# A Mamba block and a quantised FFN on one core: the scan rebuilt on single batches, its drives made by matmuls and handed over by halves of the channels

## The chip, the core and the metric

The kernel runs on one core of one Trainium2 chip. Its engines are TensorE (PE, with PEld for its weight loads), VectorE (DVE), ScalarE (ACT), GpSimd (POOL) and SyncE (SP, which here only issues DMAs). The metric is the device time of one launch in microseconds. Each engine carries out its own instructions strictly in the order of the program and waits on semaphores that others raise.

## What is computed

Four sequences of 256 tokens; `x` is 4x256x256, the context `ctx` 4x256x128. A selective state-space layer over the context is gated by the normalised `x` and added to it; then an FFN with ternary weights and 8-bit activations is added.

```
xc    = causal conv of 4 taps over in_proj_w @ ctx            # 256 channels
u     = silu(xc + conv_b);  x_dbl = x_proj_w @ u              # 8 + 16 + 16 rows
delta = softplus(dt_proj_w @ x_dbl[:8] + dt_proj_b)           # 256 channels
state = state * exp(delta_t * A) + (delta_t * u_t) * B_t      # 256 channels x 16 states, over 256 tokens
y_t   = sum over the 16 states of state * C_t
x     = x + (y + D * u) * silu(layernorm(x))
h     = layernorm(x), rounded per token to 8 bits
v     = silu(h @ gate_w' + gate_b) * (h @ val_w' + val_b)     # hidden 1024, weights rounded to -1, 0, 1 times their mean size
x     = x + (v rounded per token to 8 bits) @ out_w' + out_b
```

All of it is in float32, except that the rounded activations and the ternary weights, which bf16 holds exactly, are multiplied in bf16.

## The kernel before, in words

The four sequences are worked in two groups (`G`) of two (`BG`), so that a row holds 512 tokens (`W`). Channels lie on partitions, in two halves (`EH`). For each of 16 states and each half there is one **step** (`i` of 64): ACT writes the decay `exp(delta * A)` of 510 columns into one of three PSUM tiles (L653), POOL multiplies `du = delta * u` with the row of B, spread over the partitions by a DMA, into `drive` in SBUF (L491, 1024 columns, both halves at once), DVE scans 512 columns (L898), the scan is weighed with C and four transposes by TensorE, which start nothing and so accumulate, add the result up in `ysum` in PSUM (L1156). For 22 of the 32 states DVE weighs (L908), with a row of C that TensorE spreads from three bf16 parts into the PSUM tile `cwide` (L1177); for the ten states in `POOL_C` POOL weighs (L501) with a row that a DMA has spread.

Softplus takes `|x|`, `exp`, `relu` and `ln` on ACT and five more operations on DVE (L877 to L883; for the second group POOL does some of them), then the steps of the first group begin. The FFN of the first group is placed between the steps of the second, by tables of step numbers (`PE_GATE`, `DVE_VAL` and so on), and uses the two PSUM banks `work`; the FFN of the second group comes after the last scan and uses six banks. A token tile has 128 tokens; it has a gate and a value product of two times 512 columns, each of which is two bf16 matmuls (L1242) and one bf16 matmul of 9 rows for the bias (L1249), then DVE's product, row maximum and scales, ACT's rounding, eight transposes (L1067) and eight matmuls for the output (L1282). There are four token tiles in a group.

One loop on DVE shows how the pieces stand:

```
for i in range(G * UNITS):
    scan(i)
    if i and not on_pool(i - 1):
        weigh(i - 1)
    ...
    if i in DVE_VAL:
        ffn_value(0, DVE_VAL.index(i), 0)
...
weigh(2 * UNITS - 1)
gate_and_add(1)
```

## Time and profile before

| what | us |
|---|---|
| device time, median of 2 runs (lowest, highest) | 226.63 (225.03, 228.24) |
| device time of the profiled execution | 227.54 |
| its span, first to last instruction | 225.5 |
| busy: PE, DVE, POOL, ACT | 149.1, 186.8, 136.0, 129.2 |
| mean granted clock of TensorE | 0.803 |

Busy time is summed over the instructions of an engine; where matmuls overlap in the pipeline it counts them once. The profiled execution is 2.0 us longer than its span: what lies around the first and last instruction.

### The profile page before, as it was taken

To read this page: it belongs to the slowest core of one execution; us is meant where nothing else is said; L and a number is where in the kernel's file an instruction comes from. 1 tells how busy PE (TensorE), PEld (TensorE's weight loads), DVE (VectorE), ACT (ScalarE), POOL (GpSimd) and SP (SyncE) were. 2 spreads that over 40 slices of the span, in tenths; PEclk is the share of its full clock that TensorE was granted. 3 is DMA by queue.
4 is the path that set the end of the run, shared out by engine and by line. 5 is a ranking of instruction groups with operands and counts; after the bars stand their busy time and mean duration, and the time that the engine had idled before them with its cause. 6 is when DMAs were issued, how large, how long until landed. Compare 5 with 4: busy or idle time off the path is not lost.

```text
span 225.5 us, 2395 instructions
## 1 busy us (share of the span) xinstructions
PE 149.1 (66%) x696; PEld 93.2 (41%) x706; DVE 186.8 (83%) x284; ACT 129.2 (57%) x197; POOL 136.0 (60%) x132
## 2 busy tenths in 40 slices
PE   7982089643969196149631677925976766899983
PEld 5430054243636096039620533514435255334552
DVE  2789999998079999999999958797869998838661
ACT  2578674336585996166340768726499015376772
POOL 5036399778900999687685999999139302691000
PEclk9995558988585769758785596995589969999999
DMA  4994925051300132003002403223000000000002
GB/s 124 249 334 166 347 68 189 4 188 44 140 13 0 49 92 95 1 0 141 0 0 74 159 3 134 55 90 140 23 1 3 23 0 0 0 28 0 23 23 70
DMA packets 12689, 17.44 MB, mean 77 GB/s; under 512 B 3468, under 2 KB 9012, under 8 KB 12678
## 3 DMA queue, kind: packets, MB, share of 16 engines
q1 hardware_dynamic: 12678, 17.30, 23.5%
q8 instruction: 5, 0.08, 0.2%
q14 instruction: 6, 0.05, 0.1%
HBM read 16.11 MB, written 1.19 MB: 77 GB/s over the span
## 4 chain that ended last, share of the span: by engine, by line
DVE 20%; PE 15%; ACT 8%; issue 6%; POOL 5%; another core or an unknown queue 1%; DVEq 0%; POOLq 0%; ACTq 0%
DVE state L898 3%; DVE wstate L908 3%; PE work L1242 2%; PE work L1282 2%; DVE gam L981 2%; DVE xhat L825 2%; PE decay L1067 2%; DVE pool_state L898 2%; DVE wstage L976 2%; ACT gT L722 2%; POOL drive L491 2%; ACT decay L653 2%; ACT wstage L703 1%; PE work L1249 1%; PE decay L1242 1%
## 5 line engine op out<-in xcount | busy, mean ns | idle before, releaser
L491 POOL TENSOR_TENSOR drive<-du,b_wide 128x1024 f32<-128x1024 f32 x31 | 73.2, 2376 | 4.3 <-DVE du L889 2.5
L653 ACT ACTIVATE decay<-delta,aneg 128x510 f32<-128x510 f32 x64 | 42.9, 684 | 46.0 <-DVE state L898 23.7
L898 DVE TENSOR_TENSOR_SCAN state<-decay,drive 128x512 f32<-128x512 f32 x44 | 52.4, 1208 | 1.0 <-issue 1.0
L1156 PE MATMUL ysum<-ident,wstate 128*128 128x128 f32 x176 | 33.1, 333 | 11.5 <-DVE wstate L908 11.5
L908 DVE TENSOR_TENSOR wstate<-state,cwide 128x512 f32<-128x512 f32 x44 | 29.1, 663 | 12.2 <-issue 11.8
L1156 PEld LDWEIGHTS ysum<-ident,wstate 128*128 128x128 f32 x176 | 26.4, 173 | 18.6 <-DVE wstate L908 14.0
L501 POOL TENSOR_TENSOR pool_wstate<-pool_state,c_wide 128x1024 f32<-128x1024 f32 x10 | 23.6, 2362 | 11.2 <-PE ysum L1156 8.5
L898 DVE TENSOR_TENSOR_SCAN pool_state<-decay,drive 128x512 f32<-128x512 f32 x20 | 24.3, 1214 | 0.3 <-ACT decay L653 0.3
L1067 PE MATMUL work<-ident,wstage 128*128 128x128 f32 x80 | 14.1, 329 | 11.8 <-ACT ternary L677 8.1
L1067 PEld LDWEIGHTS work<-ident,wstage 128*128 128x128 f32 x80 | 11.7, 172 | 13.1 <-ACT ternary L677 8.5
L1177 PE MATMUL cwide<-cparts,sel 128*128 128x512 bf16 x17 | 8.2, 483 | 13.4 <-DVE wstate L908 13.4
L1242 PE MATMUL work<-ternary,qT 128*128 128x512 bf16 x43 | 15.4, 443 | 1.5 <-DVE wstage L976 0.9
L1156 PE MATMUL ysum<-ident,pool_wstate 128*128 128x128 f32 x80 | 13.8, 331 | 1.8 <-POOL pool_wstate L501 1.7
L716 ACT ACTIVATE wstage<-wstage,gam 128x512 f32<-128x512 f32 x16 | 10.6, 716 | 6.1 <-DVE gam L984 6.1
L1156 PEld LDWEIGHTS ysum<-ident,pool_wstate 128*128 128x128 f32 x80 | 12.3, 175 | 2.8 <-POOL pool_wstate L501 2.0
L509 POOL TENSOR_TENSOR xhat<-xhat,x_in 128x1024 f32<-128x1024 f32 (+1 forms) x2 | 3.6, 1816 | 16.0 <-DVE xhat L926 12.5
L976 DVE SCALAR_TENSOR_TENSOR wstage<-work,gam,wstage 128x512 f32<-128x512 f32 x12 | 8.7, 745 | 4.8 <-ACT wstage L703 3.4
L1067 PE MATMUL work<-ident,xhat 128*128 128x128 f32 x24 | 6.0, 410 | 9.5 <-ACT xhat L689 5.8
L1156 PE MATMUL ysum<-ident,skip 128*128 128x128 f32 x16 | 3.1, 355 | 13.0 <-DVE ctxT L842 10.9
L1177 PEld LDWEIGHTS cwide<-cparts,sel 128*128 128x128 bf16 x22 | 2.5, 112 | 20.5 <-DVE wstate L908 17.5
L981 DVE TENSOR_REDUCE gam<-wstage 128x1 f32<-128x1024 f32 x8 | 9.8, 1220 | 0.3
L1119 PE MATMUL work<-ctxT,wtapT 128*128 128x512 f32 x16 | 9.6, 710 | 0.0
(180 smaller groups left out, 298.8 us busy)
## 6 DMA issues: line engine op xcount, KB each, us to landing
b_wide<-bc_rows SPq DMA_DIRECT2D x16, 512.0 KB, 4.2
c_wide<-bc_rows SPq DMA_DIRECT2D x10, 256.0 KB, 3.4
x_in<-in_x SPq DMA_DIRECT2D x2, 512.0 KB, 4.5
wstage<-in_L_ffn_gate_w SPq DMA_DIRECT2D x1, 1024.0 KB, 7.2
wstage<-in_L_ffn_val_w SPq DMA_DIRECT2D x1, 1024.0 KB, 9.7
wstage<-in_L_ffn_out_w SPq DMA_DIRECT2D x1, 1024.0 KB, 9.3
ctx_in<-in_ctx SPq DMA_DIRECT2D x2, 256.0 KB, 3.9
out<-wtap SPq DMA_DIRECT2D x4, 128.0 KB, 1.7
```

Of the source, the lines that this page charges most:

```text
L491: nc.gpsimd.tensor_tensor(drive[:, m % NDR], du[:, m // NS], rows.unsqueeze(1).to_broadcast([P, EH, W]), ALU.mult).then_inc(s_drive, 1)
L501: nc.gpsimd.tensor_tensor(pool_wstate[:], pool_state[:, k % NPS], c_wide[:, k % 2].unsqueeze(1).to_broadcast([P, EH, W]), ALU.mult).then_i ...
L653: nc.scalar.activation(v[:, :, 1:L], d[:, :, 1:L], ACT.Exp, scale=aneg[:, eh, n:n + 1]).then_inc(s_decay, 1)
L716: nc.scalar.activation(v, v, ACT.Copy, bias=MAGIC, scale=gam[:, 6, t:t + 1]).then_inc(s_gq, 1)
L898: nc.vector.tensor_tensor_scan(dst, decay[i % ND][:], drive[:, i // EH % NDR, i % EH], 0.0, ALU.mult, ALU.add).then_inc(s_scan, 1)
L908: nc.vector.tensor_tensor(wstate[:, rank(i) % NWS], state[:, rank(i) % NST], cwide[:], ALU.mult).then_inc(s_wst, 1)
L976: release(nc.vector.scalar_tensor_tensor(v, bank[:], gam[:, 3, t:t + 1], v, ALU.mult, ALU.mult), name)
L981: link(nc.vector.tensor_reduce(gam[:, 5, t:t + 1], gv[:, t], axis=AX.X, op=ALU.max, apply_absolute_value=True))
L1067: return nc.tensor.matmul(dst, lhsT=src, rhs=ident[0:src.shape[0], 0:src.shape[0]], start=True, stop=True, is_transpose=True, **flags)
L1156: last = nc.tensor.matmul(ysum[:, k, eh * P:(eh + 1) * P], lhsT=src[:, k * P:(k + 1) * P], rhs=ident[:], start=start and k % LB == 0, stop ...
L1177: nc.tensor.matmul(cwide[:], lhsT=sel[:, m % NS], rhs=cparts[:, m // NS], start=True, stop=True).then_inc(s_cwide, 1)
L1242: nc.tensor.matmul(bank[:], lhsT=qT[:, d, t * P:(t + 1) * P], rhs=wT[:, d, cols], start=d == 0, stop=False)
```

## The change

The program is written anew. The four sequences are worked one by one, and a **unit** (`k` of 32, eight to a sequence) is a pair of states of one sequence, so that 512 columns are two states of 256 tokens. Drives, decays, scans, weighing and sums of a unit are handed over by halves of the channels.

- **Drives** come from TensorE. `delta` and `u` are transposed (`dT`, `uT`), DVE multiplies them into `duT` (tokens on partitions), POOL makes for each unit the matrix `diagB`, four 128x128 blocks with B on the diagonal, from `bt` with one affine select of 512 columns (`diagonals`), and four float32 matmuls of 256 columns multiply the two into one of two PSUM tiles `drive` (`drives`).
- **Decays** are four ACT operations of 255 columns a unit, into SBUF, six units deep.
- **Weighing** is done by POOL alone, twice 512 columns a unit, with rows of C that a DMA spreads; `sums` transposes as before, eight to a unit, three units (`LAG`) behind.
- **Softplus** is one table function of ACT. The rows of `dt_proj_w @ x_proj_w` are multiplied once (`wd`), so `delta` comes from `u` by four float32 matmuls of 256 columns a sequence. The skip `D * u` is four float32 matmuls of 128 columns with a diagonal of D.
- **FFN**: the bias product has one row, in float32, of 512 columns, where it had nine rows in bf16. The first three sequences are placed in the loop, and the last comes behind it. POOL rounds the hidden values and the weights, which ACT did.
- Every engine runs its own loop over `k` and tables of `k` say where it puts the rest. An engine can be at another `k` than the others.

```diff
-NDR = 4
-ND = 3
-NPS = 2
-NB = 2
-NBB = 3
-NST = 3
-NWS = 4
-UNITS = NS * EH
...
-POOL_C = (2, 5, 8, 13, 17, 19, 21, 24, 26, 28)
-POOL_WAIT, SUM_WAIT = 3, 6
...
+PAIR = 2
+UB = NS // PAIR
+UNITS = B * UB
+UW = EH * PAIR * L
+NDEC, NSTATE, NWST, NDIAG = 6, 3, 3, 3
+CPU = 2
+NCW = 4
+LAG = 3
...
+PE_WSUM, PE_ROWS, PE_SKIP = 10, (12, 12, 12, 13, 16, 18), (2, 10, 18, 26)
+PE_Q, PE_GATE = (14, 22, 30, 38), ((15, 23, 31, 39), (15, 24, 32, 40))
+PE_VAL = ((15, 23, 31, 39), (16, 25, 32, 40))
...
+        drive = [pb(f"drive{i}", [P, EH, PAIR, L]) for i in range(2)]
+        ysum = [pb(f"ysum{i}", [P, LB, DI]) for i in range(2)]
...
+            def pre_delta(b):
+
+                name = f"pre{b}"
+                t = work_tile(name)
+                for ho in range(EH):
+                    for eh in range(EH):
+                        wait_u(b, eh)
+                        last = nc.tensor.matmul(t[:, ho * L:(ho + 1) * L], lhsT=wdT[:, eh, ho * P:(ho + 1) * P],
+                                                rhs=u[:, b, eh], start=eh == 0, stop=eh == EH - 1)
+                fill(last, name)
...
+            def drives(k):
+
+                b, j = divmod(k, UB)
+                if j == 0:
+                    wait_read(pe, f"dT{b}")
+                pe.wait_ge(s_diag, k + 1)
+                if k >= 2:
+                    pe.wait_ge(s_scan, EH * (k - 1))
...
+                for eh in range(EH):
+                    for tt in range(LB):
+                        last = nc.tensor.matmul(drive[k % 2][:, eh, :, tt * P:(tt + 1) * P],
+                                                lhsT=duT[:, b % 2, tt, eh * P:(eh + 1) * P],
+                                                rhs=diagB[:, k % NDIAG, tt], start=True, stop=True)
+                    last.then_inc(s_drive, 1)
...
+            def sums(k):
+
+                b = k // UB
+                for eh in range(EH):
+                    pe.wait_ge(s_wst, EH * k + eh + 1)
+                    for n in range(PAIR):
+                        for tt in range(LB):
+                            o = n * L + tt * P
+                            last = turn(ysum[b % 2][:, tt, eh * P:(eh + 1) * P], wst[:, k % NWST, eh, o:o + P],
+                                        start=False, skip_group_check=True)
+                last.then_inc(s_ysum, 1)
...
+            def ffn_products(b, tt, kind):
...
+                for c in range(CH):
+                    name = f"{kind}{b}{tt}{c}"
+                    t = work_tile(name)
+                    cols = slice(c * BANK, (c + 1) * BANK)
+                    for d in range(2):
+                        nc.tensor.matmul(t, lhsT=qT[:, b % 2, d, tt * P:(tt + 1) * P], rhs=(gwT, vwT)[m][:, d, cols],
+                                         start=d == 0, stop=False)
+                    fill(nc.tensor.matmul(t, lhsT=rs[:, b % 2, tt * P:(tt + 1) * P], rhs=bw[m][:, cols],
+                                          start=False, stop=True), name)
...
+            for k in range(END):
+                if k < UNITS:
+                    drives(k)
+                for b in now(k, PE_SKIP):
+                    skips(b)
...
+                if LAG <= k < UNITS + LAG:
+                    sums(k - LAG)
...
-                    nc.gpsimd.tensor_tensor(drive[:, m % NDR], du[:, m // NS],
-                                            rows.unsqueeze(1).to_broadcast([P, EH, W]), ALU.mult).then_inc(s_drive, 1)
...
+            def diagonals(k):
+
+                b, j = divmod(k, UB)
+                if j == 0:
+                    wait_read(pool, f"pj{b}")
+                if k >= NDIAG:
+                    pool.wait_ge(s_drive, EH * (k - NDIAG + 1))
+                cols = bt[:, b, j].rearrange("p t n -> p (t n)").unsqueeze(2).to_broadcast([P, LB * PAIR, P])
+                nc.gpsimd.affine_select(out=diagB[:, k % NDIAG].rearrange("p t n l -> p (t n) l"), in_=cols,
+                                        compare_op=ALU.is_equal, fill=0.0, base=0, pattern=[[0, LB * PAIR], [-1, P]],
+                                        channel_multiplier=1).then_inc(s_diag, 1)
...
+            def weigh(k):
+
+                c = k // CPU
+                pool.wait_ge(s_cload[c % NCW], 16 * (c // NCW + 1))
+                if k >= NWST:
+                    pool.wait_ge(s_ysum, k - NWST + 1)
+                o = k % CPU * PAIR
+                rows = c_wide[:, c % NCW, o:o + PAIR].rearrange("p n l -> p (n l)")
...
+                    pool.wait_ge(s_scan, EH * k + eh + 1)
+                    nc.gpsimd.tensor_tensor(wst[:, k % NWST, eh], state[:, k % NSTATE, eh], rows,
+                                            ALU.mult).then_inc(s_wst, 1)
...
-                link(nc.scalar.activation(mag[:, eh], t[:], ACT.Abs, bias=dtb[:, eh:eh + 1]))
-                nc.scalar.activation(mag[:, eh], mag[:, eh], ACT.Exp, scale=-1.0).then_inc(s_expln, 1)
-                release(nc.scalar.activation(pre[:, eh], t[:], ACT.Relu, bias=dtb[:, eh:eh + 1]), f"pre{g}{eh}")
-                act.wait_ge(s_expln, 2 * (EH * g + eh) + 1)
-                nc.scalar.activation(lnw[:, eh], mag[:, eh], ACT.Ln, bias=1.0).then_inc(s_expln, 1)
...
+                for eh in range(EH):
+                    last = nc.scalar.activation(delta[:, b, eh], t[:, eh * L:(eh + 1) * L], ACT.Softplus,
+                                                bias=dtb[:, eh:eh + 1])
+                release(last, f"pre{b}")
...
-                nc.scalar.activation(v[:, :, 1:L], d[:, :, 1:L], ACT.Exp,
-                                     scale=aneg[:, eh, n:n + 1]).then_inc(s_decay, 1)
...
+                if i >= NDEC:
+                    act.wait_ge(s_scan, EH * (i - NDEC + 1))
+                for eh in range(EH):
+                    for n in range(PAIR):
+                        col = j * PAIR + n
+                        last = nc.scalar.activation(decay[:, i % NDEC, eh, n, 1:L], delta[:, b, eh, 1:L], ACT.Exp,
+                                                    scale=aneg[:, eh, col:col + 1])
+                    last.then_inc(s_decay, 1)
...
+            def scan(k):
+
+                if k >= NSTATE:
+                    dve.wait_ge(s_wst, EH * (k - NSTATE + 1))
+                for eh in range(EH):
+                    dve.wait_ge(s_decay, EH * k + eh + 1)
+                    dve.wait_ge(s_drive, EH * k + eh + 1)
+                    nc.vector.tensor_tensor_scan(state[:, k % NSTATE, eh],
+                                                 decay[:, k % NDEC, eh].rearrange("p n l -> p (n l)"),
+                                                 drive[k % 2][:, eh].rearrange("p n l -> p (n l)"), 0.0,
+                                                 ALU.mult, ALU.add).then_inc(s_scan, 1)
...
+            def du_turned(b):
+
+                if b:
+                    wait_read(dve, f"uT{b}")
+                if b >= 2:
+                    dve.wait_ge(s_drive, EH * UB * (b - 1))
+                t = wait_full(dve, f"dT{b}")
+                release(nc.vector.tensor_tensor(duT[:, b % 2].rearrange("p t e -> p (t e)"), t,
+                                                uT[:].rearrange("p t e -> p (t e)"), ALU.mult), f"dT{b}")
...
-                nc.vector.tensor_tensor(wstate[:, rank(i) % NWS], state[:, rank(i) % NST], cwide[:],
-                                        ALU.mult).then_inc(s_wst, 1)
...
+            def normalise(b):
+
+                t0, t1 = b * LB, (b + 1) * LB
+                dve.wait_ge(s_rstd, b + 1)
...
```

TensorE, before: from the middle of the second group, where the FFN of the first is done. `ysum` takes the sums, `work` the products.

```order
L1177 MATMUL cwide<-cparts,sel 128x512
L1156 MATMUL ysum<-ident,wstate 128x128 x8
L1156 MATMUL ysum<-ident,pool_wstate 128x128 x8
L1156 MATMUL ysum<-ident,wstate 128x128 x4
L1242 MATMUL work1<-ternary,qT 128x512 x2
L1249 MATMUL work1<-bias_rows,acol 128x512
L1242 MATMUL work0<-ternary,qT 128x512 x2
```

TensorE, after: the units 23 and 24 (`diagB` and `duT` give the drives of one unit, `convw` and `ctx_in` hold the biases here).

```order
L312 MATMUL drive1<-diagB,duT 128x2x128 x4
L215 MATMUL ysum0<-ident,wst 128x128 x8
L395 MATMUL work1<-ternary,qT 128x512 x2
L397 MATMUL work1<-ctx_in,rs 128x512
L395 MATMUL work0<-ternary,qT 128x512 x2
L397 MATMUL work0<-ctx_in,rs 128x512
L395 MATMUL work1<-ternary,qT 128x512 x2
L397 MATMUL work1<-convw,rs 128x512
L395 MATMUL work0<-ternary,qT 128x512 x2
L397 MATMUL work0<-convw,rs 128x512
L312 MATMUL drive0<-diagB,duT 128x2x128 x4
L215 MATMUL ysum0<-ident,wst 128x128 x8
```

Between two products of the FFN there now stand four matmuls for the drives and eight transposes, and the bias product reads `rs`, one row, in float32.

POOL, before: steps of the second group.

```order
L491 TENSOR_TENSOR drive<-du,b_wide 128x1024
L501 TENSOR_TENSOR pool_wstate<-pool_state,c_wide 128x1024
L491 TENSOR_TENSOR drive<-du,b_wide 128x1024 x2
L501 TENSOR_TENSOR pool_wstate<-pool_state,c_wide 128x1024
L491 TENSOR_TENSOR drive<-du,b_wide 128x1024 x3
L501 TENSOR_TENSOR pool_wstate<-pool_state,c_wide 128x1024
```

POOL, after: the end of unit 17 and the units 18 to 21 (`quantise` is the line L667).

```order
L612 TENSOR_SCALAR xh<-x_in,mv,nv 128x256 x2
L623 AFFINE_SELECT diagB<-bt 128x512
L637 TENSOR_TENSOR wst<-state,c_wide 128x512 x2
L667 TENSOR_SCALAR wstage<-wstage,gam 128x1024
L623 AFFINE_SELECT diagB<-bt 128x512
L637 TENSOR_TENSOR wst<-state,c_wide 128x512 x2
L623 AFFINE_SELECT diagB<-bt 128x512
L637 TENSOR_TENSOR wst<-state,c_wide 128x512 x2
L667 TENSOR_SCALAR wstage<-wstage,gam 128x1024
L623 AFFINE_SELECT diagB<-bt 128x512
L637 TENSOR_TENSOR wst<-state,c_wide 128x512 x2
```

The product of 1024 columns for the drive has gone, an affine select stands in its place, and each unit has two weighings of 512 columns.

DVE, after, where the first sequence ends (units 9 to 11; the scans are the rows L892):

```order
L892 SCALAR_TENSOR_TENSOR state<-decay,drive1 128x512 x2
L904 TENSOR_TENSOR duT<-work0,uT 128x512
L892 SCALAR_TENSOR_TENSOR state<-decay,drive0 128x512 x2
L921 TENSOR_TENSOR ysum0<-ysum0,szT 128x512
L922 TENSOR_TENSOR xh<-ysum0,x_in 128x512
L879 BN_STATS stats<-xh 128x6 x2
L882 BN_AGGR mv<-stats 128x2 x2
L892 SCALAR_TENSOR_TENSOR state<-decay,drive1 128x512 x2
L933 TENSOR_SCALAR ysum0<-xh,mv,nv 128x256 x2
L937 TENSOR_REDUCE gam<-ysum0 128x2
L939 TENSOR_SCALAR gam<-gam 128x2
L940 RECIPROCAL gam<-gam 128x2
```

Ahead of these rows stand the weight scales, behind the scan of unit 8; they wait for `wsum`, which TensorE makes in its unit 10. L904 in unit 9 waits for `dT2` of TensorE's unit 11; and L933 in unit 11 waits for POOL's unit 13 (`POOL_FIN`).

## Rows read from the trace of the kernel before

**Rows 1.** The page: busy times (engine, us, share), PE in 40 slices, granted clock.

```profile
PE 149.1 (66%) x696; PEld 93.2 (41%) x706; DVE 186.8 (83%) x284; ACT 129.2 (57%) x197; POOL 136.0 (60%) x132
...
PE   7982089643969196149631677925976766899983
...
PEclk9995558988585769758785596995589969999999
```

**Rows 2.** Busy time by stage: stretch, length, each engine's busy us, PEclk, DMA, GB/s.

```profile
15.00:30.00 15.00, 3.48 (x13) 2.16 (x15) 14.00 (x20) 10.90 (x18) 9.54 (x12) 0.60 0.77 260
...
165.00:187.00 22.00, 14.63 (x83) 9.76 (x84) 20.18 (x31) 10.50 (x15) 9.30 (x4) 0.92 0.02 7
187.00:226.00 39.00, 32.24 (x184) 17.16 (x187) 24.54 (x58) 22.61 (x39) 11.08 (x37) 1.00 0.06 21
```

**Rows 3.** Groups by line: busy us, mean ns of one, idle before and its releasers.

```profile
L491 POOL TENSOR_TENSOR drive<-du,b_wide 128x1024 f32<-128x1024 f32 x31 | 73.2, 2376 | 4.3 <-DVE du L889 2.5 <-DVE state L898 1.8
...
L653 ACT ACTIVATE decay<-delta,aneg 128x510 f32<-128x510 f32 x64 | 42.9, 684 | 46.0 <-DVE state L898 23.7 <-DVE pool_state L898 19.5 <-DVE du L883 2.8
...
L898 DVE TENSOR_TENSOR_SCAN state<-decay,drive 128x512 f32<-128x512 f32 x44 | 52.4, 1208 | 1.0 <-issue 1.0
...
L908 DVE TENSOR_TENSOR wstate<-state,cwide 128x512 f32<-128x512 f32 x44 | 29.1, 663 | 12.2 <-issue 11.8 <-PE cwide L1177 0.4
...
L898 DVE TENSOR_TENSOR_SCAN pool_state<-decay,drive 128x512 f32<-128x512 f32 x20 | 24.3, 1214 | 0.3 <-ACT decay L653 0.3
...
L689 ACT ACTIVATE xhat<-xhat,gam 128x256 f32<-128x256 f32 x8 | 3.5, 497 | 8.6 <-DVE gam L951 8.6
```

**Rows 4.** Timeline of PE in the head (start us, us, engine, line, count): float32 convolution.

```profile
8.78 3.60 PE L1119 MATMUL ysum<-ctxT,wtapT 128*128 128x512 f32 x8
...
10.07 0.19 PEld L1119 LDWEIGHTS ysum<-ctxT,wtapT 128*128 128x128 f32 x1 [0.24 <-issue]
10.50 0.19 PEld L1119 LDWEIGHTS ysum<-ctxT,wtapT 128*128 128x128 f32 x1 [0.24 <-issue]
```

**Rows 5.** Timeline of PE behind the last scan: products, transposes, output matmuls.

```profile
203.04 0.60 PE L1242 MATMUL work<-ternary,qT 128*128 128x512 bf16 x2
203.57 0.38 PE L1249 MATMUL work<-bias_rows,acol 9*128 9x512 bf16 x1
203.89 0.60 PE L1242 MATMUL work<-ternary,qT 128*128 128x512 bf16 x2
...
208.09 0.66 PE L1067 MATMUL work<-ident,wstage 128*128 128x128 f32 x4
208.58 0.60 PE L1067 MATMUL decay<-ident,wstage 128*128 128x128 f32 x4
209.02 0.59 PE L1242 MATMUL decay<-ternary,qT 128*128 128x512 bf16 x2
...
215.93 1.05 PE L1282 MATMUL work<-ternary,gT 128*128 128x256 bf16 x8
```

**Rows 6.** Groups of POOL by form.

```profile
L435 POOL TENSOR_SCALAR skip<-u,dskip 128x512 f32<-128x512 f32 x4 | 2.9, 732 | 0.0
...
L489 POOL TENSOR_TENSOR drive<-du,b_wide 128x512 f32<-128x512 f32 x2 | 2.6, 1292 | 5.1 <-DVE du L883 5.1
...
L443 POOL TENSOR_TENSOR nv<-nv,half 128x2 f32<-128x2 f32 x2 | 1.4, 710 | 0.2
...
L461 POOL TENSOR_SCALAR du<-mag 128x1024 f32<-128x1024 f32 x1 | 1.1, 1051 | 11.5 <-ACT lnw L632 11.5
...
L418 POOL TENSOR_SCALAR_AFFINE_SELECT ident<-ident 128x128 f32<-128x128 f32 x1 | 0.3, 293 | 0.2 <-POOL ident L417 0.2
```

**Rows 7.** Timeline, DVE in the head: the first scan.

```profile
27.16 1.22 DVE L898 TENSOR_TENSOR_SCAN state<-decay,drive 128x512 f32<-128x512 f32 x1
```

**Rows 8.** Timeline of PE: the last sums, and the next product.

```profile
186.99 1.25 PE L1156 MATMUL ysum<-ident,wstate 128*128 128x128 f32 x8 [1.33 <-DVE wstate L908]
...
197.40 1.04 PE L1242 MATMUL decay<-ternary,qT 128*128 128x512 bf16 x4
```

More of the change, by code:

```diff
@@ new lines, in block_program @@
+        banks = [work[0][:], work[1][:]]
+        for d in drive:
+            for eh in range(EH):
+                banks.append(d[:, eh].rearrange("p n l -> p (n l)"))
+        for y in ysum:
+            banks.append(y[:].rearrange("p t e -> p (t e)"))
+        c_rows = nc.dram_tensor("c_rows", (B * NS, L), F32, kind="Internal").ap()
+        s_inproj, s_convw, s_projw = sem("in_proj_loaded"), sem("taps_loaded"), sem("projections_loaded")
+        s_ctx = [sem(f"ctx_loaded{i}") for i in range(2)]
@@ L340, in _ @@
             x_v = x.rearrange("b (c p) d -> p (b c) d", p=P)
+            out_v = out.rearrange("b (c p) d -> p (b c) d", p=P)
             def load(dst, src, done):
@@ L408, in _ @@
+            for b in range(1, B):
+                store_c(b)
+            for c in range(NCW, UNITS // CPU):
+                b = c * CPU // UB
+                sp.wait_ge(s_cstored[b], 16)
+                load_c(c)
+            for c in range(NT):
+                wait_read(sp, f"out{c // LB}{c % LB}")
+                sp.dma_start(out_v[:, c], x_in[:, c]).then_inc(s_out, 16)
+            sp.wait_ge(s_out, 16 * NT)
         @block.gpsimd
@@ new lines, in channels, with softplus @@
+            def channels(b):
+                t = wait_full(act, f"xc{b}")
+                for eh in range(EH):
+                    last = nc.scalar.activation(u[:, b, eh], t[:, eh * L:(eh + 1) * L], ACT.Silu,
+                                                bias=convb[:, eh:eh + 1])
+                release(last, f"xc{b}")
+            def softplus(b):
+                t = wait_full(act, f"pre{b}")
+                for eh in range(EH):
+                    last = nc.scalar.activation(delta[:, b, eh], t[:, eh * L:(eh + 1) * L], ACT.Softplus,
+                                                bias=dtb[:, eh:eh + 1])
+                release(last, f"pre{b}")
@@ new lines, in _ @@
+            for eh in range(EH):
+                cols = slice(eh * P, (eh + 1) * P)
+                ins = nc.vector.tensor_tensor(wtapT[:, :, cols], t[:, cols].unsqueeze(1).to_broadcast([P, TAPS, P]),
+                                              taps[:, :, cols], ALU.mult)
+                if eh == 0:
+                    ins.then_inc(s_wtap, 1)
+                else:
+                    release(ins, "inp")
+            dve.wait_ge(s_exp, 1)
+            nc.vector.tensor_scalar(aneg[:], aneg[:], -1.0, None, ALU.mult).then_inc(s_aneg, 1)
```

1577 lines of the change are left out of this document (582 added, 995 removed).

## Prediction

> **What bounds the kernel now.** I read the page first, then the busy times by stage, the groups by line, and last the timeline of TensorE at the two ends. DVE is busy 186.8 of 225.5 us and TensorE 149.1 [rows 1]. DVE has 64 scans (52.4 + 24.3 = 76.7 us, 1.21 each) and 44 weighings (29.1 us, 0.66 each) [rows 3]; POOL has 31 products of 2.38 us for the drives. None of them is full, and the decays show why: ACT sat idle 46 us before them, nearly all of it until a scan of DVE had freed a decay tile [rows 3]. So from the first scan at 27.2 us [rows 7] to the last sums at 187.0 [rows 8] DVE sets the pace, with POOL close beside it; behind that TensorE does, busy 32.2 of 39 us at the full clock [rows 2]. The reader should see that TensorE is not the bound in the middle and that its clock there is not full either: 0.60 where it worked 3.5 of 15 us, 0.92 where it worked 14.6 of 22, 1.00 where it worked 32.2 of 39 [rows 2].
>
> **What the change does to the four engines.** The scans stay as they are: 64 of 512 columns, one operand from PSUM and one from SBUF as now, 77 us. DVE loses all 29.1 us of weighing, and most of its work on softplus: 158 us at most (186.8 - 29.1). POOL loses the drives (73.2 us) and gets all the weighing: 64 x 1.29 = 83 us [rows 6]. Its affine select of 512 columns isn't in the trace; the bounds are 0.29 for 128 columns and 1.05 for a one-input operation of 1024 [rows 6], and I take 0.62, between them by size, so 32 x 0.62 = 20. The rest of POOL's loop is 6 normalisings of 256 columns (half of 0.73), 3 weight roundings of 2048 (2.1 each), 2 bias rows of 1024 (1.05), 4 roundings of hidden values (1.05), 3 finishings (0.71 + 1.29 + 0.2) and one more power (about 1.2): 22.6. Together 125 us. ACT has 128 decays of 255 columns; a 256-column operation takes 0.50 [rows 3], so 64 us for 42.9, and even with nothing taken away it would be busy 129.2 - 42.9 + 64 = 150. None of the three can fill the loop more than TensorE does, as follows.
>
> **TensorE's prices at the full clock.** A float32 convolution of four taps, 512 columns each, is 8 records in 3.60 us [rows 4]: two records a matmul. Their weight loads start 0.43 apart, so a matmul of 512 columns costs 0.86, and one of 256 columns 0.43 if cost goes with columns. Transposes of 128 columns: eight of them run from 208.09 to 209.02, 0.12 each [rows 5]. One product of the FFN for 512 columns: from 203.04 to 203.89, 0.85, of which the 9-row bias takes 0.32 [rows 5]. The bias is now float32, 0.86 + 0.1 for the change of operands, so such a product costs 0.53 + 0.95 = 1.48: this alone is 0.63 x 4 = 2.5 us more on each of eight token tiles. Eight output matmuls: 1.05 less the last one's drain, 0.9 [rows 5].
>
> **TensorE's loop**, from the first drive to the last sums, piece by piece:
> - drives: 32 units x 4 x 0.43 = 55.0 us, all new; they replace nothing on TensorE but the 22 spreadings of C
> - sums: 32 x 8 x 0.12 = 30.7, as many transposes as now
> - convolution, `delta` and B and C of three sequences: 3 x (8 + 4 + 2) x 0.43 = 18.1, and three times eight short records at 0.12 = 2.9
> - other transposes: 24 of u and delta, 16 of the gate, 48 of weights, 18 of the FFN's input: 106 x 0.12 = 12.7
> - the skip: 16 matmuls of 128 columns, between 0.22 (by columns) and 0.34 (with loads showing): 0.28 x 16 = 4.5
> - FFN in the loop: 6 tiles x 4 x 1.48 = 35.5, and 4 tiles turned and put out at 0.96 + 0.9 = 7.4
>
> The sum is 167 us, 5.2 a unit, against 125 for POOL and 77 + FFN work for DVE. The loop is **bound by TensorE**. The two PSUM tiles of drives hide the scans (2.42 a unit) behind matmuls, so they cost nothing as long as DVE is less than two units late.
>
> **Ends.** Head: the first convolution started at 8.8 us [rows 4]; now it waits for the taps, spread over 128 partitions by a DMA, so about the same, and takes 3.6 again. Then silu 0.5, `delta` 1.7, softplus 1.0 where six operations on ACT and DVE stood for each half, 3 us of TensorE's other work that is queued ahead of the turning of delta (`project`, `turn_u`, `contexts`), 0.5 for the turning, 0.7 for `duT`: first drive at about 20, where the first scan now is at 27.2 [rows 7]. Bounds 17 and 23. Tail: from the end of the last sums (188.2) to the next product 9.2 us [rows 8], the same chain of one sequence now; two tiles of products, 8 x 1.48 = 11.8; and from the last product (215.9 [rows 5]) to the end of the span 9.6: about 31 us with POOL's 1.05 for the rounding. Before, 38.5 us lay behind the last sums' start.
>
> **Waits within the loop.** TensorE also waits, at places that the order shows. DVE's weight scales (unit 8) wait for TensorE's unit 10, its `duT` of unit 9 for unit 11: the scans 9 and 10 are late by about 4 us, and drives 11 and 12 need them. DVE's normalising (unit 11, 19, 27) waits for POOL's unit 13, 21, 29, with two weighings (2.6 each) ahead of it: 3 us for the first sequence, about 1 each for the others, where long products stand close. The 48 weight transposes go through two banks, which ACT reads at about 0.7 for each four of 0.5: 3 us. Together 12, with 0 and 25 as bounds. For the clock I take 0.97 of full over the loop, since TensorE would work over nine tenths of it and had 1.00 at 83% and 0.92 at 66% [rows 2]: 5 us, bounds 0 and 15.
>
> **Sum.** 20 + 167 + 12 + 5 + 31 = 235 us of span, +2.0 for what lies around it = 237 against 227.5 in the profiled execution; that one is 0.9 above the median, so **236 us** against 226.6, 4% slower.
>
> **A rule of the skill.** The price of a 256-column float32 matmul leans on hidden weight loads. In the trace the loads of the convolution take 0.19 each and start 0.43 apart [rows 4], which is twice 512 columns at 2.4 GHz, so nothing of them shows. The Trainium skill (TensorE: Matmul & The Clock Gate, sections "LDWEIGHTS (loading the stationary operand)" and "The mechanism" of packing) says that a load takes its columns divided by 1.2 in ns, 107 for 128, and overlaps a running matmul only in another row group. By that every record would pay 107 ns: 27 us on the drives alone. The trace disagrees for 512 columns; for 256 no row shows it, and it is the third rival.
>
> **Rivals.**
> 1. *The waits are covered* and the clock is full: 20 + 167 + 31 + 2 = 220, to 226 with a few of the waits. For it: POOL and DVE each have 40 us of room in the loop. Against: every engine keeps its order, and the places above are fixed. I price it at 222.
> 2. *TensorE isn't the bound* (the side of faster): if a float32 matmul of 256 columns costs one short record, 0.22, the 170 of them (128 drives, 24 + 12 + 6) give back 36 us; the loop falls to 131, POOL's 125 with its waits decides from there on, and the time is 20 + 143 + 31 + 2 = 196. Against it: two records each, and cost by columns [rows 4].
> 3. *Weight loads show*: the third matmul of a product takes 0.32 where 512 columns take 0.21, so 0.1 can be exposed [rows 5]. On 340 short records that is 34 us, less what waits would have taken: 262.
> 4. *The chain of units couples the engines*: a scan needs the weighing three units back, drives the scan two back, sums POOL. If POOL's extra work, 5 to 8 us around units 10 to 15 and at each sequence's end, comes on top of TensorE's and isn't hidden, and the clock falls with each idle stretch (0.92, and 0.60 where TensorE idles [rows 2]), waits are 25 and the clock's loss 15: 259.
>
> **Chances.** Forecast 0.50 (own range 229 to 246), rival 1 0.21, rival 2 0.06, rival 3 0.10, rival 4 0.13. The range runs from 219 to 262, which leaves out rival 2, and the upper ends of 3 and 4. A measurement of this kernel tells about 2% from no change, so faster means under 222.1 and slower over 231.2. Faster: rival 2 and nearly half of 1, 0.16. Within 2%: the rest of 1 and the low end of the forecast, 0.24. Slower: 0.60.
>
> **What would show it.** In the profile after: TensorE busy above 200 us and with the most busy share, granted clock above 0.9; drives in two records of about 0.21 apart, 1.7 us a unit; first scan near 20; about 31 us behind the last sums; POOL's 512-column products at 1.29 and selects near 0.6; DVE's idle time put down to drives. I am wrong if TensorE sits idle over 40 us of the loop (then a chain of waits is the bound), if the chain of waits runs over POOL, or if the short float32 matmuls are not 0.43.

## The result and the profile after

The changed kernel takes **262.6 us** (median of 11 executions, 253.8 to 266.9) against 227.7 (10 executions, 224.7 to 229.4) for the kernel before beside it. The ratio of the undisturbed executions is **1.132, interval 1.118 to 1.146**; the medians stand at 1.15, because most executions of the changed kernel lie above 257 and only the two fastest count as undisturbed, so differences to this kernel are taken below between the fastest executions. The profiled execution is the fastest, 253.8 us with a span of 251.8. I had forecast 236, with 219 to 262 as the range.

The page of the changed kernel: busy times, PE in 40 slices, granted clock (as [rows 1]), and the chain of waits.

```profile
PE 233.1 (93%) x1088; PEld 158.0 (63%) x1094; DVE 134.8 (54%) x203; ACT 120.3 (48%) x239; POOL 138.0 (55%) x146
...
PE   6889999999967999999799999999999998699984
...
PEclk9999999999989999779999979999995558655557
...
PE 88%; DVE 5%; ACT 3%; issue 2%; DMA 2%; ACTq 0%; DVEq 0%
```

TensorE is the bound, as forecast: 93% busy, 88% of the chain, and the three others have 48 to 55%. But the last line of slices says what the forecast had excluded: the clock is at 5 and 6 tenths in most of the last quarter, where TensorE has few gaps. By stage, as [rows 2]:

```profile
22.00:66.00 44.00, 44.00 (x252) 38.02 (x251) 21.10 (x26) 27.62 (x57) 28.46 (x29) 1.00 0.40 134
...
88.00:110.00 22.00, 21.95 (x86) 12.44 (x85) 11.07 (x14) 11.93 (x21) 17.58 (x17) 0.86 0.17 60
...
176.00:198.00 22.00, 21.81 (x84) 11.67 (x86) 12.51 (x16) 5.48 (x9) 11.01 (x9) 0.80 0.04 13
198.00:220.00 22.00, 18.48 (x67) 9.60 (x66) 8.59 (x21) 4.70 (x9) 3.27 (x4) 0.66 0.04 12
220.00:252.00 32.00, 27.48 (x61) 9.40 (x60) 7.26 (x14) 5.14 (x8) 2.25 (x2) 0.55 0.03 9
```

The reader should compare the first row with the others: 44.00 of 44 us busy at clock 1.00 while no product of the FFN runs, and 21.95 of 22 at 0.86, 21.81 of 22 at 0.80 where many do. Full business doesn't keep the clock here. The groups by line, which answer to [rows 3] and [rows 6]:

```profile
L637 POOL TENSOR_TENSOR wst<-state,c_wide 128x512 f32<-128x512 f32 x64 | 79.9, 1271 | 15.1 <-PE ysum L215 7.6
L892 DVE TENSOR_TENSOR_SCAN state<-decay,drive 128x512 f32<-128x512 f32 x64 | 73.8, 1200 | 25.6 <-PE drive L312 25.5
L312 PE MATMUL drive<-diagB,duT 128*128 128x256 f32 x256 | 64.3, 397 | 4.8 <-DVE state L892 3.4
...
L756 ACT ACTIVATE decay<-delta,aneg 128x255 f32<-128x255 f32 x128 | 52.7, 497 | 2.2 <-DVE state L892 2.1
...
L623 POOL TENSOR_SCALAR_AFFINE_SELECT diagB<-bt 128x512 f32<-128x512 f32 x32 | 20.3, 638 | 18.0 <-PE drive L312 18.0
```

The scans idle for the drives (25.5 us); the reverse is small: TensorE waited 3.4 us for scans in all. Then PE's timeline (start, duration, engine, line), a unit and a product at the full clock, and products in the tail, as [rows 5]:

```profile
91.77 1.89 PE L312 MATMUL drive<-diagB,duT 128*128 128x256 f32 x8
93.50 1.04 PE L215 MATMUL ysum<-ident,wst 128*128 128x128 f32 x8
...
94.90 1.12 PE L397 MATMUL work<-ctx_in,rs 1*128 1x512 f32 x2
95.95 0.60 PE L395 MATMUL work<-ternary,qT 128*128 128x512 bf16 x2
96.49 1.12 PE L397 MATMUL work<-ctx_in,rs 1*128 1x512 f32 x2
...
218.14 2.07 PE L397 MATMUL work<-ctx_in,rs 1*128 1x512 f32 x2
220.15 1.03 PE L395 MATMUL work<-ternary,qT 128*128 128x512 bf16 x2
221.11 2.07 PE L397 MATMUL work<-ctx_in,rs 1*128 1x512 f32 x2
```

A product takes 1.59 us from bias to bias at 2.4 GHz (94.90 to 96.49) and 2.97 at 1.2 GHz (218.14 to 221.11). The drives of a unit take 1.73 (91.77 to 93.50).

### The profile page after: what moved, and what is told of

Read it like the earlier page. It is cut to its first block, busy times and chain, and to the rows that moved or that the text cites. A ratio compares the mean times of both kernels' runs of the same rounds, so it can differ in the third digit from the quotient of the medians.

```text
span 251.8 us, 3143 instructions
## 1 busy us (share of the span) xinstructions
PE 233.1 (93%) x1088; PEld 158.0 (63%) x1094; DVE 134.8 (54%) x203; ACT 120.3 (48%) x239; POOL 138.0 (55%) x146
## 4 chain that ended last, share of the span: by engine, by line
PE 88%; DVE 5%; ACT 3%; issue 2%; DMA 2%; ACTq 0%; DVEq 0%
PE drive L312 24%; PE work L397 15%; PE ysum L215 12%; PE work L215 7%; PE work L395 7%; PE drive L397 3%; PE work L232 3%; PE work L250 2%; PE work L421 2%; DMA convw<-in_L_xattn_conv_w 2%; PE drive L395 2%; PE drive L232 1%; DVE state L892 1%; PE ysum L329 1%; PE ysum L232 1%
## 5 line engine op out<-in xcount | busy, mean ns | idle before, releaser
L637 POOL TENSOR_TENSOR wst<-state,c_wide 128x512 f32<-128x512 f32 x64 | 79.9, 1271 | 15.1 <-PE ysum L215 7.6
L892 DVE TENSOR_TENSOR_SCAN state<-decay,drive 128x512 f32<-128x512 f32 x64 | 73.8, 1200 | 25.6 <-PE drive L312 25.5
L312 PE MATMUL drive<-diagB,duT 128*128 128x256 f32 x256 | 64.3, 397 | 4.8 <-DVE state L892 3.4
L312 PEld LDWEIGHTS drive<-diagB,duT 128*128 128x128 f32 x256 | 48.0, 197 | 15.8 <-issue 7.8
L756 ACT ACTIVATE decay<-delta,aneg 128x255 f32<-128x255 f32 x128 | 52.7, 497 | 2.2 <-DVE state L892 2.1
L667 POOL TENSOR_SCALAR wstage<-wstage,gam 128x1024 f32<-128x1024 f32 x8 | 9.0, 1121 | 55.9 <-DVE gam L962 55.9
L215 PE MATMUL ysum<-ident,wst 128*128 128x128 f32 x256 | 36.8, 292 | 0.0
L215 PEld LDWEIGHTS ysum<-ident,wst 128*128 128x128 f32 x256 | 32.3, 152 | 6.0 <-issue 3.4
L623 POOL TENSOR_SCALAR_AFFINE_SELECT diagB<-bt 128x512 f32<-128x512 f32 x32 | 20.3, 638 | 18.0 <-PE drive L312 18.0
L397 PE MATMUL work<-convw,rs 1*128 1x512 f32 x28 | 20.6, 823 | 0.0
L397 PE MATMUL work<-ctx_in,rs 1*128 1x512 f32 x28 | 19.7, 789 | 0.0
## 6 DMA issues: line engine op xcount, KB each, us to landing
wstage<-in_L_ffn_val_w SPq DMA_DIRECT2D x1, 1024.0 KB, 12.2
```

Source lines behind the costliest of these rows:

```text
L215: return nc.tensor.matmul(dst, lhsT=src, rhs=ident[0:src.shape[0], 0:src.shape[0]], start=start, stop=True, is_transpose=True, **flags)
L312: last = nc.tensor.matmul(drive[k % 2][:, eh, :, tt * P:(tt + 1) * P], lhsT=duT[:, b % 2, tt, eh * P:(eh + 1) * P], rhs=diagB[:, k % NDIAG ...
L397: fill(nc.tensor.matmul(t, lhsT=rs[:, b % 2, tt * P:(tt + 1) * P], rhs=bw[m][:, cols], start=False, stop=True), name)
L623: nc.gpsimd.affine_select(out=diagB[:, k % NDIAG].rearrange("p t n l -> p (t n) l"), in_=cols, compare_op=ALU.is_equal, fill=0.0, base=0, ...
L637: nc.gpsimd.tensor_tensor(wst[:, k % NWST, eh], state[:, k % NSTATE, eh], rows, ALU.mult).then_inc(s_wst, 1)
L756: last = nc.scalar.activation(decay[:, i % NDEC, eh, n, 1:L], delta[:, b, eh, 1:L], ACT.Exp, scale=aneg[:, eh, col:col + 1])
```

## Experiments: how many rows the bias product fills

The theory after this result: the product for the bias, whose operands have one row, costs more than its columns say and lets the clock fall; the rivals are that float32 is at fault, whatever the rows, or the new organisation as a whole. The first three kernels below, and the kernel before with one row in float32, ran beside the kernel before at 226.1 us (fastest 224.5).

**All 128 rows.** The same two records, but the operands fill the array; 127 rows of the stationary one are nought.

```diff
-        rs = sb("rs", [1, 2, L])
+        rs = sb("rs", [P, 2, L])
+        bwf = [ctx_in[:].rearrange("p c d -> p (c d)"), convw[:]]
...
-                    fill(nc.tensor.matmul(t, lhsT=rs[:, b % 2, tt * P:(tt + 1) * P], rhs=bw[m][:, cols],
+                    fill(nc.tensor.matmul(t, lhsT=rs[:, b % 2, tt * P:(tt + 1) * P], rhs=bwf[m][:, cols],
...
+            nc.gpsimd.memset(rs[:], 0.0)
...
```

> The changed kernel, with the bias product of the FFN made over 128 rows instead of one (127 rows of the stationary operand are zero, so the result is the same). Columns, passes and order stay. Theory R (one-row float32 matmuls keep TensorE busy, but its clock falls to 1.2 GHz while they take most of its time): granted clock 0.97 or more, products 1.6 us each from first to last, about 31 us behind the last sums, 226 to 232 us, 1.00 to 1.02 of the kernel before. Rival I (the clock falls for another reason: the short waits between products, or the idle piece behind the last scan): clock 0.85 as in the changed kernel, 253 to 262 us. Rival P (the clock is the same matter in both, only lengths count): no difference either, 253 to 262 us.

Measured: **222.9 us** (220.2 to 223.9), ratio to before 0.985 [0.972, 0.999], granted clock 0.975. Fastest against fastest (220.2 and 253.8) it is 33.6 us below the changed kernel, for the same result. It is also below the 226 to 232 that I expected, because a product got shorter as well, which I had not foreseen. Timeline of PE with the weight loads, one product; first the version with 128 rows, then the changed kernel:

```profile
96.72 0.59 PE L396 MATMUL work<-ternary,qT 128*128 128x512 bf16 x2
96.94 0.41 PEld L398 LDWEIGHTS work<-ctx_in,rs 128*128 128x128 f32 x2
97.15 1.02 PE L398 MATMUL work<-ctx_in,rs 128*128 128x512 f32 x2
98.01 0.59 PE L396 MATMUL work<-ternary,qT 128*128 128x512 bf16 x2
```

```profile
94.59 0.38 PE L395 MATMUL work<-ternary,qT 128*128 128x512 bf16 x1
94.90 0.29 PEld L397 LDWEIGHTS work<-ctx_in,rs 1*128 1x128 f32 x2 [0.42 <-issue]
...
95.95 0.11 PEld L395 LDWEIGHTS work<-ternary,qT 128*128 128x128 bf16 x2 [0.76 <-issue]
```

With 128 rows the load of the bias starts at 96.94, 0.21 us ahead of its matmul (97.15), while the pair from 96.72 still runs, and a product takes 1.29 (96.72 to 98.01). With one row no load runs ahead: the load of the bias starts with its matmul at 94.90, 0.31 us after the matmul ahead of it began, the load behind it not before 95.95, with its own matmul, and a product takes 1.59. So 0.30 of each of the 32 products, 9.6 us, is this. I put the other 24 us down to the clock, by subtraction; the same stretches show it:

```profile
88.00:110.00 22.00, 21.41 (x117) 15.55 (x116) 13.78 (x17) 14.52 (x27) 18.50 (x19) 1.00 0.19 66
...
176.00:198.00 22.00, 18.57 (x103) 11.72 (x102) 14.15 (x30) 6.45 (x12) 8.71 (x9) 1.00 0.02 7
```

It is less busy in both and at 1.00. The clock of this kernel does fall at two places where TensorE has just idled, in 66 to 88 us (0.84) and from about 199 us, but there it is back by 202.6, in the middle of the products.

**No bias product.** Each product is the two bf16 matmuls.

```diff
...
-                    fill(nc.tensor.matmul(t, lhsT=rs[:, b % 2, tt * P:(tt + 1) * P], rhs=bw[m][:, cols],
-                                          start=False, stop=True), name)
+                    fill(last, name)
```

> The changed kernel without the bias products of gate and value (left out: those two biases, which are zero in these inputs). 32 products lose 1.05 us each, 34 us at the full clock. Theory R: the clock is full as well, which gives back some 25 us more: 195 to 203 us, clock 0.95 or more. Rival I: only the lengths go, at the clock of now: 212 to 222 us, clock near 0.85.

(That text calls the biases of these inputs zero; they are not, and this kernel leaves them out of its result.) Measured: **203.3 us** (200.5 to 203.6), ratio 0.899 [0.889, 0.909], clock 0.98. By the fastest executions the 32 bias products together cost 53.3 us in the changed kernel and 19.7 with 128 rows. The latter is less than the 32 x 0.86 = 27.5 us of their records; without them TensorE idles 24.9 us instead of 21.2, so a part of them stood in time that is idle otherwise.

**One row in bf16.** This tells rows from float32.

```diff
-        rs = sb("rs", [1, 2, L])
+        rs = sb("rs", [1, 2, L], BF16)
+        bwh = sb("bwh", [1, 2, HID], BF16)
...
```

> The changed kernel with the bias product in bf16, still one row (the biases and their token scales are rounded to bf16). 1.05 us of each product becomes about 0.3, 24 us at the full clock. Theory R: one-row work is then about a third of a product instead of two thirds, and the clock stays full most of the time: 203 to 212 us. Rival I: 24 to 30 us less than the changed kernel, 225 to 233 us, clock near 0.85.

Measured: **215.3 us** (213.2 to 216.8), ratio 0.953 [0.945, 0.962], above the 203 to 212 that I expected. It is 12.7 us slower than no bias at all (213.2 against 200.5). At the full clock a product takes 0.85 here (178.56 to 179.41) and 0.43 without a bias (`no_bias`, 183.61 to 185.33 for four): two bf16 records, and the third costs 0.42 and not the 0.21 of its columns, since its load isn't ahead either. Over 32 products that is up to 13.4 us. The clock comes on top in the tail alone; in the loop, from 88 to 190 us, it is 1.00. TensorE's tail at 1.2 GHz, though from 191.0 to 203.0 one matmul follows the other:

```profile
191.03 1.03 PE L396 MATMUL work<-ternary,qT 128*128 128x512 bf16 x2 [0.69 <-ACT qT L710]
...
192.54 1.03 PE L396 MATMUL work<-ternary,qT 128*128 128x512 bf16 x2
193.50 0.60 PE L398 MATMUL work<-bwh,rs 1*128 1x512 bf16 x1
194.04 1.03 PE L396 MATMUL drive<-ternary,qT 128*128 128x512 bf16 x2
```

That is 1.50 a product. Here the clock fell where TensorE had idled (1.79, 0.49 and 0.69 us from 187 to 191), and it didn't come back in 12 us of such products. The kernel `nine_rows_unmoved` of the next section has the same records in the same order and the same type, with 128 rows in the bias operand, and its tail starts at 1.2 GHz too:

```profile
196.78 0.63 PE L404 MATMUL work<-ternary,qT 128*128 128x512 bf16 x1 [1.09 <-ACT qT L732]
...
199.77 0.63 PE L406 MATMUL drive<-brow,rs 128*128 128x512 bf16 x1
...
202.06 0.38 PE L406 MATMUL drive<-brow,rs 128*128 128x512 bf16 x1
```

After 4.7 us of products (from 196.78 to about 201.5) the record of 512 columns is back at 0.38, the full clock. So one-row operands in bf16 keep the clock from rising again; that they make it fall while TensorE is busy is seen with float32 alone.

**The same in the kernel before**, whose bias product reads ones and noughts here, so that the bias is left out: one row in float32, then in a second kernel 128 rows (`ones[:]` and `nought[:]`), beside before at 227.3.

```diff
...
-                fill(nc.tensor.matmul(banks[TILE[name][0]], lhsT=acol[rows, t * P:(t + 1) * P],
-                                      rhs=bias_rows[rows, cols], start=False, stop=True), name)
+                fill(nc.tensor.matmul(banks[TILE[name][0]], lhsT=ones[0:1, 0:P],
+                                      rhs=nought[0:1], start=False, stop=True), name)
```

> The kernel before, with its bias product of 9 rows in bf16 replaced by one of one row in float32, of ones and zeros (left out: the two biases). 32 products get 0.7 us longer at the full clock: 12 us in the part behind the scans, where TensorE is the bound, and up to 8 in the loop. Theory R: the clock falls to 1.2 GHz behind the scans, products there take near 3 us, 250 to 262 us. Rival I: clock 1.00 there, products 1.6 us, 238 to 246 us.

> The kernel before, with its bias product of 9 rows in bf16 replaced by one of 128 rows in float32, of ones and zeros (left out: the two biases). Same columns and passes as in the run with one row, 1.29 us a product by the rows of the first runs, where it is 0.85 now. Theory R (the rows in use decide): clock 1.00 behind the scans, 16 x 0.44 = 7 us there and up to 5 in the loop, 232 to 240 us. Rival L (the long float32 product is what costs the clock in this kernel, whatever its rows): 255 to 268 us.

Measured: **265.3 us** (259.4 to 269.0) with one row, and **235.4** (235.2 to 236.7) with 128, ratio to before 1.042 [1.035, 1.050]. The new organisation isn't needed for the effect: by the fastest executions the kernel before loses 34.9 us by one-row float32 records (259.4 against 224.5), and 10.1 by full ones (235.2 against 225.0). Busy time of the last stage, with one row (clock 0.71), and from the kernel with 128 (1.00):

```profile
230.00:263.00 33.00, 29.27 (x96) 13.07 (x94) 8.99 (x19) 10.97 (x18) 0.00 (x0) 0.71 0.06 20
```

```profile
198.00:220.00 22.00, 22.00 (x95) 11.95 (x94) 10.99 (x23) 11.34 (x20) 5.62 (x20) 1.00 0.03 12
```

**32 rows**, in the changed kernel: the version with 128 rows, cut to `rs[0:32]` and `bwf[m][0:32]`, also beside 227.3.

> The changed kernel with the bias product over 32 rows (31 of them zero). If the clock follows how much of the array works, a quarter is near to one row: clock below 0.93, 240 to 262 us. If only a one-row operand is bad: clock 0.97 and 223 to 230 us, as with 128 rows.

Measured: **243.2 us** (242.8 to 245.0), ratio 1.075 [1.066, 1.083], clock 0.92. That is between the two. Its loads are exposed as with one row (1.59 a product), so that 9.6 of the 22.5 us above the full rows (242.8 against 220.2) are those. Its clock falls later: it is 1.00 from 176 to 198 us, where the changed kernel has 0.80, then as the rows show.

```profile
176.00:198.00 22.00, 21.87 (x100) 11.54 (x98) 13.45 (x18) 5.00 (x7) 10.76 (x9) 1.00 0.04 13
198.00:220.00 22.00, 18.03 (x60) 6.78 (x58) 7.68 (x21) 5.23 (x10) 3.26 (x4) 0.67 0.04 12
220.00:243.00 23.00, 18.75 (x48) 7.74 (x46) 6.10 (x13) 3.76 (x6) 2.24 (x2) 0.50 0.03 11
```

The place is this, in TensorE's timeline:

```profile
204.96 0.38 PE L216 MATMUL drive<-ident,gam 128*1 128x128 f32 x2 [1.79 <-DVE gam L942]
205.84 1.09 PE L216 MATMUL drive<-ident,xh 128*128 128x128 f32 x4 [0.49 <-ACT xh L785]
```

With 32 rows the clock is 1.00 from 18 to 205 us. It fell behind idle time, at about 206, and not while TensorE was busy; then it stayed at 1.2 GHz through all the products of the tail, 207.61 to 231.34. Between 32 rows and one, both at 1.59 a product, lie 11.1 us (242.8 and 253.8). As the pitch is the same, exposed loads alone don't decide on the clock.

## Experiments: what else the rebuilt kernel pays for

**Drives in bf16**, on top of the 128 rows: `duT` and `diagB` are rounded to bf16, so one record of 256 columns stands for two.

```diff
-        duT = sb("duT", [P, 2, LB, DI])
+        duT = sb("duT", [P, 2, LB, DI], BF16)
...
-        diagB = sb("diagB", [P, NDIAG, LB, PAIR, P])
+        diagB = sb("diagB", [P, NDIAG, LB, PAIR, P], BF16)
```

> The kernel with the bias product over 128 rows, and the drives' matmuls in bf16 (du and B are rounded to bf16). The 128 drive matmuls fall from 0.43 to near 0.11 us: 41 us less for TensorE. Theory T (the loop is bound by TensorE alone): 182 to 190 us. Rival C (the chain of scan, weighing, sums and drives, or POOL with 138 us, is close behind): 195 to 210 us.

Measured: **205.5 us** (205.3 to 206.6), ratio 0.910 [0.903, 0.917]. TensorE is busy 164.9 us instead of 199.4, 34.5 less, and the time falls by 17.4 (222.9 to 205.5), half of it, within the 195 to 210 of the rival. The chain of waits of this kernel says where the rest went.

```profile
PE 49%; DVE 25%; POOL 11%; issue 9%; DMA 2%; ACT 1%; POOLq 1%; SPq 0%; DVEq 0%; ACTq 0%
```

As soon as TensorE has room, scans and weighings of the same unit decide with it, and TensorE waits 13.9 us for scans instead of 4.2: the coupling that the fourth rival described is there, but only behind TensorE's work.

**An exact bias at a low price: nine bf16 rows in an operand of 128**, as the kernel before has it in nine (each bias and each token's number as three bf16 parts, the other rows nought), and two steps of VectorE put at later units, to take the waits of the prediction away.

```diff
-DVE_X, DVE_DU, DVE_WSCALE = 3, (6, 9, 17), 8
+DVE_X, DVE_DU, DVE_WSCALE = 3, (6, 11, 17), 10
...
-        rs = sb("rs", [1, 2, L])
+        rs = sb("rs", [P, 2, L], BF16)
+        brow = sb("brow", [P, 2, HID], BF16)
...
+        apart = sb("apart", [P, LB, P])
...
```

> The changed kernel with the exact bias product of the kernel before: token scales and biases each split in three bf16 parts, 9 rows that matter, here in an operand of 128 rows with zeros, one bf16 matmul of 512 columns; and with the weight scales two units later and du of the third sequence two units later on DVE, so that scans 9 and 10 aren't held up. A product falls from 1.29 (128 rows in float32) to 0.65 us, 32 x 0.64 = 20 us; the two moved steps give up to 5. Theory R with T: 199 to 206 us, clock 0.97. Rival C: 207 to 215 us.

Measured: **221.6 us** (219.6 to 222.2), ratio 0.979 [0.970, 0.987]. That is 15.6 us above the theory's range and 6.6 above the rival's. TensorE is busy 17.6 us less than with 128 float32 rows, and the time is the same within 1.4. The timelines of PE, then of DVE, where the first sequence ends:

```profile
78.42 0.60 PE L224 MATMUL work<-ident,wstage 128*128 128x128 f32 x4
93.60 4.90 PE L224 MATMUL work<-ident,wstage 128*128 128x128 f32 x20 [14.59 <-DVE duT L927]
```

```profile
84.94 0.99 DVE L956 TENSOR_SCALAR ysum<-xh,mv,nv 128x256 f32<-128x256 f32 x2 [6.38 <-POOL nv L616]
...
92.87 0.68 DVE L927 TENSOR_TENSOR duT<-work,uT 128x512 f32<-128x512 f32 x1
```

`duT` now stands behind the normalising, which waits 6.4 us for GpSimd, and behind a dozen small steps; TensorE waits 14.6 us for it. I had moved a step past a longer wait than the one it was to be spared. Two kernels put it right: the steps back where they were, and each one unit later only, ahead of the normalising.

```diff
-DVE_X, DVE_DU, DVE_WSCALE = 3, (6, 11, 17), 10
+DVE_X, DVE_DU, DVE_WSCALE = 3, (6, 9, 17), 8
```

```diff
-DVE_X, DVE_DU, DVE_WSCALE = 3, (6, 11, 17), 10
+DVE_X, DVE_DU, DVE_WSCALE = 3, (6, 10, 17), 9
```

> The kernel of nine_rows_bf16 with the two steps of VectorE back where the changed kernel has them: the weight scales behind the scan of unit 8, duT of the second sequence in unit 9. In the trace of nine_rows_bf16 duT stood behind the normalising and the new small steps on the bias, and TensorE waited 14.6 us for it (78.9 to 93.6). Theory M (the moved steps are what that kernel lost): that wait shrinks to the 2 + 2 us that the version with 128 float32 rows shows at this place, and the time is 221.6 less 10 to 14, 207 to 212. Rival A (the nine rows' own small steps on VectorE, the two extra roundings and the loads of the bias rows are what it lost): the long wait stays whatever the order, within 2 us of 221.6.

> The kernel of nine_rows_unmoved with the weight scales behind the scan of unit 9 and duT of the second sequence in unit 10, each one unit later than in the changed kernel and both ahead of the normalising in unit 11. In the version with 128 float32 rows VectorE waits 5.1 us for the sums of the weights and 4.0 for the turned delta here, and TensorE 1.9 + 1.9 for the drives. If those waits are a matter of order, they go: 3 to 4 us less than nine_rows_unmoved, 204 to 208, the best of all exact versions. Rival: scans 9 and 10 then come early but duT late, drives of the second sequence wait in its place, and the time is the same within 1.5 us.

Measured beside before at 225.5: **216.0 us** (214.4 to 216.3), ratio 0.955 [0.951, 0.960], and **214.8** (212.4 to 215.6), 0.949 [0.942, 0.955]. The first theory had the right cause and too large a size: 5.6 us came back of 10 to 14. The wait of 14.6 us is gone, but TensorE now waits 9.4 us for scans, where the version with 128 float32 rows waits 4.2. In the second kernel the two waits for scans are gone, and one for ScalarE stands in their place:

```profile
81.78 3.86 PE L224 MATMUL work<-ident,wstage 128*128 128x128 f32 x16 [4.18 <-ACT ternary L798]
```

The gain is 1.2 us, not distinct from none; its rival was right. A last kernel moved the setting up of the bias operands out of GpSimd's first unit, and the turning of the tokens ahead of that of the bias numbers:

```diff
             nc.gpsimd.memset(half[:], -0.5).then_inc(s_const, 1)
+            nc.gpsimd.memset(apart[:], 0.0)
+            link(nc.gpsimd.memset(brow[:], 0.0))
...
-                if k == 0:
+                if k == 3:
                     split_biases()
...
```

> The kernel of nine_rows_steps_9_10 with two more edits of order. The two memsets of the bias operands (0.3 + 1.8 us) go ahead of GpSimd's loop, where it idles 5.5 us, and the splitting of the biases (1.3) from unit 0 to unit 3; and TensorE turns the rounded tokens ahead of the rows of bias numbers. In the trace of nine_rows_steps_9_10 TensorE waits 1.6 us for an affine select that stands behind the memsets (22.42), and 3.6 us for the bias numbers at the start of the tail, with the rounded tokens ready 1.3 us earlier. If both waits lie on the path: 2 us less at the head and 1 at the tail, 211 to 213 and a span near 208. Rival: the head's time is lost again at the normalising of the first sequence, where GpSimd's chain (the weights' rounding, 2 us each) is what TensorE waits for, 4.2 us: then 214 to 215, no change within 0.5%.

Measured: **214.1 us** (212.6 to 214.5), ratio to before (227.7) **0.946 [0.940, 0.952]**. The rival's time was right, its place only in part. The drives from the second unit on start 1.8 us earlier, and TensorE reaches its wait of 4.2 us for ScalarE 1.8 us earlier; that wait is as long as before and takes nothing back. By 98 us the two kernels are 0.2 us apart: the wait for a scan is longer (3.4 for 2.6), and the transposes behind it take longer, since the clock is at 1.2 GHz for nearly all of 91 to 98 us (0.52 granted):

```profile
95.17 1.92 PE L224 MATMUL ysum<-ident,wst 128*128 128x128 f32 x8
```

In `nine_rows_steps_9_10` the same eight take 1.38, at a granted clock of 0.67 from 93 to 98.2 us. This is the fastest kernel here that computes the reference's result with the bias exact: 5.4% below the kernel before, and 16% below the changed one (212.6 against 253.8).

## Why the prediction was wrong, step by step

- **TensorE becomes the bound: right.** 93% busy, 88% of the chain; the others have room. POOL's prices held for the weighing, 1.27 (1.29), and for the affine select, which no row had shown, 0.64 (0.62), but not for the normalising of 256 columns: 1.22 each for half of 0.73, some 5 us over the six of the loop. DVE's scans took 1.20 (1.21).
- **TensorE's prices: right but for one.** Drives 1.73 a unit (4 x 0.43), eight transposes 0.88 (0.97), no load exposed between 128-row operands: the third rival fell, and so did the second. The product with a one-row bias costs 1.59, not the 1.48 of "0.53 + 0.95": the price leaned on loads that are hidden, which holds among operands of 128 rows and not beside one of one row. It is 3.5 us over the 32 products. The trace of the kernel before had a sign of it: its product with nine rows took 0.85 [rows 5], and the same three bf16 records with 128 rows take 0.65 (`nine_rows_unmoved`, 202.28 to 202.93).
- **Head: right.** First drive at 18.6 (about 20).
- **Waits of 12 us in the loop: right in place for the first, too large in sum.** The drives 11 and 12 waited 3.4 us for scans (4 forecast). At the normalising TensorE waited for nothing (5 forecast), for the weight banks 0.5 us (3). From the first drive to the last sums it was idle some 6 us in all (183.7 of 190.0 busy).
- **"For the clock I take 0.97 of full over the loop, since TensorE would work over nine tenths of it": this is the step that failed.** It took the clock to follow the busy share, from three stages in which both rose together [rows 2]. Here TensorE is busier than in any of them and has 0.80 and 0.55. From 189.3 us on it runs at 1.2 GHz until shortly before the last eight matmuls (248.0), but for some 7 us from 210 on. Loop and head end at 208.6 for 204, though the waits came out smaller: in these 190 us the granted clock is 0.91, which costs some 17 us by an estimate (0.09 of the 184 us that TensorE is busy) where the forecast had 5. Behind the last sums lie 43.2 us for 31, of which the eight products take 23.3 (217.58 to 240.91) for 11.8. The two, 4.6 and 12.2 us, are the 16.8 us between the forecast span of 235 and 251.8. No trace shows where the other executions, up to 266.9 us, spend the rest.
- With the clock and the loads mended and nothing else (128 rows), the time is 222.9, beside the first rival's 222. That is partly luck: the rival had each product at 1.48, and with 128 rows it takes 1.29, 6 us less over the 32. What filled the gap is 7 us of idle time in the loop, which the rival's 220 had at nothing. The sum of the records held: TensorE is busy 164.3 us in this loop, for 167 less the 4.6 of the cheaper products, and 30.6 us lie behind the last sums for 31.
- The rule on the clock: the section "What's actually happening" of the Trainium skill's TensorE: Matmul & The Clock Gate says that the gate follows how busy TensorE has been. In the stages without one-row operands the trace agrees (44.00 of 44 us at 1.00); with them it disagrees (27.48 of 32 us busy at 0.55). The section "LDWEIGHTS (loading the stationary operand)" of the same page of the Trainium skill makes a load's time a matter of its columns alone. The trace agrees that the rows don't change a load's duration (0.19 us with 128 rows, 0.18 with one, the shortest of each at the full clock), but whether a load hides depends on rows here: 1.29 against 1.59 us a product.

What stays open: whether it is the number of rows itself that decides on the clock, or something that goes with it. 1, 32 and 128 rows give 262.6, 243.2 and 222.9 us, and 127 rows of noughts are enough to keep it. No kernel here has a full operand with its load exposed, so exposed loads may have a share beside the rows. Open too is why the executions of the changed kernel spread over 13 us, where the four with 128 rows spread over 4.

## What to carry to other kernels

A matmul with one row isn't a cheap one: its weight load shows on both sides, and in this kernel many of them between full ones in float32 cost a busy TensorE its clock. Fill the unused rows with noughts, or put the bias in as few bf16 parts in a full operand. And before a step is moved behind another to spare it a wait, look up how long the other one waits.

## What the chip showed that I had not expected

- TensorE below its full clock while 86% to 99% busy: 21.81 of 22 us at 0.80, 27.48 of 32 at 0.55, in the changed kernel; and 0.71 at 29.27 of 33 us in the kernel before with one-row records, where the full ones had 1.00.
- One row in bf16 keeps a clock low that has fallen: 1.50 us a product for 12 us without a gap, for 0.85 at the full clock; with 128 rows of bf16 the clock was back after 4.7 us.
- An operand of 128 rows that are nearly all nought keeps the clock; with 32 rows TensorE kept it as long as it was busy, and lost it behind idle time, at about 206 us, until the end of the products (one row: 189, amid busy time).
- A weight load runs ahead of the end of the matmul before it between operands of 128 rows (1.29 us a product), and not where 1 or 32 rows follow 128 or the reverse (1.59 in both). Nine rows in bf16 cost 0.85 a product, 128 rows 0.65.
